# Re-cutting an attention kernel's token blocks from 3, 3, 3, 4 tiles to 3, 3, 4, 3

## The chip, the cores and the metric

The kernel runs on all 8 cores of one Trainium2 chip, each core working on its own part of the data. The metric is the device time in microseconds (us) of the slowest core; lower is better.

## What is computed

`x` has the shape (4, 32, 98, 384): batch 4, 32 time steps, 98 positions, 384 channels. It is normalised over groups of 12 channels (with the mean and variance over time and positions), goes through causal attention over the 32 time steps at each position with 12 heads of 32 channels, then through an output projection with a bias, and is added to the input:

```
xn   = groupnorm(x, 32 groups)
q, k, v = split(xn @ w_qkv.T)
attn = softmax(mask(q @ k.T * 32**-0.5))       # 32 x 32 per head and position
out  = x + (attn @ v) @ w_proj.T + b_proj
```

## The kernel before

Each core owns half a batch entry: 49 positions of 32 tokens, 1568 tokens. Four positions make a *tile* of 128 tokens; there are 13 tiles, numbered 0 to 12, and tile 12 (`LAST`) has only one position, 32 tokens. Tiles are gathered in four *blocks* of 3, 3, 3 and 4 tiles: 384, 384, 384 and 416 tokens (`BLOCKS`, `BLOCK_N`, `BLOCK_END`, L36 to L40). The block is the unit of loading x (one piece of `x_all` for each), of the q, k and output products, and of the stores.

**Products.** One *unit* is a 128-row result in one of four PSUM banks (`acc`), made by `product` (L315) with 9 matmuls: every fp32 operand is split into a high and a low part in fp32r, and three of the four part products are taken for each of three chunks of 128 channels. A matmul loads 128 columns of weights and then streams its other operand.

- `("k", b, e)` and `("q", b, e)`: the e-th third of k or q of block b. Each matmul streams the tokens of the block (L352); e goes from 0 to 2.
- `("v", t, 0)`: v of tile t (L347); each matmul streams 384 columns.
- `("y", b, e)`: the e-th third of the output projection of block b (L349); each matmul streams the tokens of the block. It waits until the attention outputs of the whole block are split: `o_split` at least `BLOCK_END[b]`.

A unit waits until the bank that it takes, used by the unit four places earlier, was read: for q, k and v by ScalarE (`keep`), for y by VectorE (`add_y`, L541, which adds the result and the bias to x in place).

**Attention.** It goes by pairs of tiles, in eight groups g = 0 to 7. In group g TensorE issues, in this order: the scores of tiles 2g and 2g+1 (`score`, L366), the products of probabilities and v of tiles 2g-3 and 2g-2 (`attend`, L385), then the units listed in `FILLS[g]`. Between a tile's scores and its attend stands a chain on the other engines:

- VectorE: `mask_and_peak` (L509, L511)
- GpSimd: `shift` (L661)
- ScalarE: `exponential`
- VectorE: `sum_and_invert` (L516 to L520)
- GpSimd: `normalise_p` (L668)
- VectorE: `turn_p` (a transpose, L528)

After an attend ScalarE takes the high part of its output (`split_hi`, L465) and VectorE the low part (`split_lo`, L535); both wait for both tiles of the pair. GpSimd also subtracts the bias from v (`bias_v`).

Every engine runs its list in a fixed order written by hand. VectorE's list for a group is: `mask_and_peak` of both new tiles; `split_lo` of the attended ones; `sum_and_invert` of the first new tile; `turn_p` of tile 2g-1; the first `add_y` of the group; `sum_and_invert` of the second new tile; the second `add_y`; `turn_p` of the first new tile; the remaining `add_y`.

**The units of each group**, by `FILLS`:

| group | scores | attends | units after them |
|---|---|---|---|
| 3 | 6, 7 | 3, 4 | v6, q and k of block 3 (4 units), v7 |
| 4 | 8, 9 | 5, 6 | v8, y(0,0), y(0,1), y(0,2), v9 |
| 5 | 10, 11 | 7, 8 | v10, y(1,0), y(1,1), v11 |
| 6 | 12 | 9, 10 | y(1,2), y(2,0), y(2,1), y(2,2) |
| 7 | none | 11, 12 | y(3,0), y(3,1), y(3,2) |

**Around it.** Ahead of the groups all of x is loaded in 12 pieces (the first four are the blocks, the others the half of the batch entry that another core owns, for the statistics). VectorE takes statistics of each piece (L566), ScalarE and GpSimd split the blocks into high and low parts (L472, L702), the weights are scaled and split, and q and k of block 0 are made. Queue SP stores a block when its third y unit was added (L301); for block 3 each third by itself (L306).

ScalarE's `keep` of a q or k unit waits on `scored`, so that it doesn't overwrite the buffer of two blocks earlier while that is still read. There are two buffers for q and k, three for the attention output (`OTS`).

Of the kernel before, what the change touches and what calls it, by code (L numbers as in the profile page):

```python
# [12 lines left out]
P = 128  # L13
B, T, N, C = 4, 32, 98, 384
HD = 32
H = C // HD
KC = C // P
# [15 lines left out]
OWN = N // 2  # L33
OWN_TOKENS = OWN * T
FULL = OWN // QUADS
BLOCKS = [3, 3, 3, 4]  # L36
NB = len(BLOCKS)
TILES = sum(BLOCKS)
BLOCK_N = [3 * P, 3 * P, 3 * P, 3 * P + T]
BLOCK_END = [3, 6, 9, TILES]  # L40
BLOCK_MAX = max(BLOCK_N)
assert FULL * QUADS + 1 == OWN and TILES == FULL + 1 and sum(BLOCK_N) == OWN_TOKENS


TILE = [(b, j * P, P) for b in range(NB) for j in range(3)] + [(NB - 1, 3 * P, T)]
LAST = TILES - 1

PIECE_W = [KC * n for n in BLOCK_N] + [1024, 1024, 512, 512, 480, 432, 384, 336]  # L50
assert sum(PIECE_W) == KC * N * T
# [20 lines left out]
def kq(b):  # L72
    return [(kind, b, e) for kind in "kq" for e in range(KC)]
# [7 lines left out]
ATTENDS = [[t for t in (2 * g - 3, 2 * g - 2) if 0 <= t < TILES] for g in range(GROUPS)]  # L81

FILLS = [[("v", 0, 0)] + kq(1) + [("v", 1, 0)],
         [("v", 2, 0)] + kq(2)[:4] + [("v", 3, 0)],
         [("v", 4, 0)] + kq(2)[4:] + kq(3)[:2] + [("v", 5, 0)],
         [("v", 6, 0)] + kq(3)[2:] + [("v", 7, 0)],
         [("v", 8, 0)] + [("y", 0, e) for e in range(KC)] + [("v", 9, 0)],
         [("v", 10, 0)] + [("y", 1, 0), ("y", 1, 1)] + [("v", 11, 0)],
         [("y", 1, 2)] + [("y", 2, e) for e in range(KC)],
         [("y", 3, e) for e in range(KC)]]  # L90
assert len(FILLS) == GROUPS
ORDER = PROLOGUE + sum(FILLS, [])
Y_ORDER = [u for u in ORDER if u[0] == "y"]
# [23 lines left out]
def done_count(unit):  # L117

    return ORDER.index(unit) + 1
# [12 lines left out]
def windowed_norm_attention_kernel(nc, x, w, b_proj, out):  # L132
    with ExitStack() as ctx:
        def sb(name, shape, dt=F32):
            return ctx.enter_context(nc.sbuf_tensor(name, shape, dt))

        def sem(name):
            return ctx.enter_context(nc.semaphore(name))
# [12 lines left out]
        v = [spare[:, 2 * KC * BLOCK_MAX + C * i:2 * KC * BLOCK_MAX + C * (i + 1)] for i in range(4)]  # L151
# [5 lines left out]
        pT_pair = [sb(f"pT_pair{i}", [P, H, PAIR, T]) for i in range(2)]  # L157
        oT = [[sb(f"oT_{s}{i}", [P, KC, max(BLOCK_N[i::OTS])], F32R) for s in ("hi", "lo")] for i in range(OTS)]
        peak = sb("peak", [P, 2, H])
# [35 lines left out]
        def v_of(t):  # L195

            return v[3 if t == LAST else t % 3]
# [40 lines left out]
        scored = sem("scored")  # L238
# [12 lines left out]
        def wait(eng, s, n):  # L251

            if n > 0:
                eng.wait_ge(s, n)
# [5 lines left out]
        def own_tokens(b):  # L260
            at = BIAS_N + sum(BLOCK_N[:b])
            return slice(at, at + BLOCK_N[b])

        def acc_of(unit):

            kind, i, _ = unit
            n = C if kind == "v" else BLOCK_N[i]
            first = BIAS_N if i == 0 and kind in "kq" else 0
            a = acc[ORDER.index(unit) % ACCS]
            return a[:, first:first + n], a[:, 0:first + n]  # L270

        def parts_of(tensor, first, n):

            return tensor[:, :, first:first + n].rearrange("p c (r n) -> p r c n", n=min(n, HALF))

        def o_parts(t):
            n, at = TILE[t][2], t % 2 * KC * HALF
            return o_bank[:, 0:max(1, n // HALF), at:at + KC * HALF].rearrange("p r (c n) -> p r c n", c=KC)[:, :, :, 0:min(n, HALF)]
# [31 lines left out]
        def _(pe):  # L310
# [4 lines left out]
            def product(unit):  # L315
# [11 lines left out]
                if kind == "y":  # L327

                    pe.wait_ge(o_split, BLOCK_END[i])
                    pe.wait_ge(wp_split, 1)  # L330
                if kind in "qkv":

                    pe.wait_ge(x_split, (TILE[i][0] if kind == "v" else i) + 1)
                    pe.wait_ge(mean_split, 1)
# [3 lines left out]
                for s, (xi, wi) in enumerate(PASSES):  # L338
                    for k in range(KC):
# [4 lines left out]
                        if kind == "v":  # L344
                            b, first, _ = TILE[i]
                            at = own_tokens(b).start + first
# [9 lines left out]
            def score(t):  # L356
                b, first, n = TILE[t]

                pe.wait_ge(kept, kept_count(("q", b, KC - 1)))
                wait(pe, masked, t // 2 * 2)  # L360
                for c in range(KC):
                    for q in range(n // T):
                        for r in range(PAIR):
                            at = slice(HALF * r, HALF * r + HALF)
                            to = t % 2 * KC * HALF + c * HALF
                            mm = pe.matmul(s_bank[T * q:T * q + T, r, to:to + HALF],  # L366
                                           qT[b % 2][at, c, first + T * q:first + T * q + T],
                                           k_pair[b % 2][at, c, first // T + q, :, :].rearrange("p s k -> p (s k)"),
                                           start=True, stop=True, tile_position=(HALF * r, T * q))
                mm.then_inc(scored, 1)  # L370

            def attend(t):
                n = TILE[t][2]

# [48 lines left out]
        @block.scalar  # L423
        def _(act):
            def keep(unit):
                kind, i, e = unit
                spot = ORDER.index(unit)
                act.wait_ge(acc_done, spot + 1)
                src = acc_of(unit)[0]
                if kind == "v":  # L430
                    if i == LAST:

                        for at in (slice(T, 2 * T), slice(2 * T, P)):
                            a = act.copy(v_bias[at, :], src[at])
                        a.then_inc(v_bias_kept, 1)
                    else:

                        wait(act, attended, i - 2)
                    n = TILE[i][2]
                    act.copy(v_of(i)[0:n, :], src[0:n]).then_inc(kept, 1)  # L440
                    return
                wait(act, scored, 3 * (i - 1))
                if kind == "q":
                    act.wait_ge(bias_kept, e + 1)
                    act.activation(qT[i % 2][:, e, 0:BLOCK_N[i]], src, ACT.Identity, bias=bias[:, e:e + 1]).then_inc(kept, 1)  # L445
                    return
                act.wait_ge(k_bias_kept, e + 1)
                for slot in range(PAIR):
                    a = act.activation(k_pair[i % 2][:, e, 0:BLOCK_N[i] // T, slot, :], src.rearrange("p (n k) -> p n k", k=T),  # L449
                                       ACT.Identity, bias=k_bias[:, e, slot:slot + 1], scale=parity[:, slot:slot + 1])  # L450
                a.then_inc(kept, 1)

            def exponential(t):
                n = TILE[t][2]
                act.wait_ge(shifted, t + 1)
                p = probs[t % 2][0:n]
                act.activation(p, p, ACT.Exp, scale=SCALE).then_inc(exped, 1)

            def split_hi(t):
                b, first, n = TILE[t]  # L460
                act.wait_ge(attended, t + 1 + t % 2)
                if b >= OTS:

                    act.wait_ge(acc_done, done_count(("y", b - OTS, KC - 1)))
                act.copy(parts_of(oT[b % OTS][0], first, n), o_parts(t)).then_inc(o_hi, 1)  # L465


            act.wait_ge(cleared, 1)
            act.activation(warm[:, :], zero[:, :], ACT.Exp)
            for b in range(NB):  # L470
                act.wait_ge(x_loaded[b], 16)
                act.copy(xs[0][:, :, own_tokens(b)], piece(x_all, b)).then_inc(x_hi, 1)  # L472

            act.wait_ge(rstd_ready, 1)
            for kind, k, at in W_STEPS:
                n = KINDS.index(kind)
                act.wait_ge(w_loaded[kind], 16)
                act.activation(ws[0][:, n, k, at], w_raw[:, n, k, at], ACT.Copy, scale=rstd[:, :]).then_inc(w_hi, 1)  # L478
            for unit in PROLOGUE:
                keep(unit)  # L480
            for g in range(GROUPS):
                units = [unit for unit in FILLS[g] if unit[0] != "y"]
                for t in ATTENDS[g]:
                    split_hi(t)
                for n in range(2):
                    for t in SCORES[g][n:n + 1]:
                        exponential(t)
                    for unit in units[n:n + 1]:
                        keep(unit)
                for unit in units[2:]:  # L490
                    keep(unit)
                if g == 1:

                    act.wait_ge(w_loaded["p"], 16)
                    act.copy(ws[0][:, 3, :, :], w_raw[:, 3, :, :]).then_inc(wp_hi, 1)
# [283 lines left out]
```

## Time and profile before

| what | value |
|---|---|
| median of 3 runs | 128.58 us (128.05 to 128.68) |
| the profiled execution's own time | 128.72 us |
| its span on the slowest core (core 6) | 127.0 us |
| spans of the eight cores | 123.6 to 127.0 us |
| mean granted clock | 0.987 on cores 0, 5 and 6 (spans of 126.5, 126.5 and 127.0 us), 1.000 on the other five |
| busy on core 6 | TensorE 105.6 us (83%), VectorE 75.7 (60%), GpSimd 60.1 (47%), ScalarE 51.7 (41%) |

The span runs from the first to the last instruction of a core. The time of an execution is the slowest core's with what lies around it, here 1.7 us more than the span. "Granted clock" is the share of TensorE's full clock that was granted: 1.00 is 2.4 GHz and 0.50 is 1.2 GHz. The chain is the work that ended last, followed back from the end through whatever released each step.

### The profile page before, as it was taken

How to read it: one execution, taken by the hardware profiler on the slowest of the kernel's cores; microseconds unless marked ns; L12 is line 12 of the kernel's file. 1: busy time of each engine (PE TensorE's matmuls, PEld its weight loads, DVE VectorE, ACT ScalarE, POOL GpSimd, SP SyncE). 2: the span in 40 equal slices, each digit the busy share in tenths (PEclk: the TensorE clock that was granted, in tenths of full speed). 3: DMA queues.
4: the chain of work that ended last, by engine and by line, in shares of the span. 5: the costliest groups of instructions: out<-in, count | busy, mean ns of one | idle time of the engine just before them, and what ended most of it. 6: DMA issues, size and time to landing. Idle time of an engine off the chain costs nothing.

```text
span 127.0 us, 3877 instructions; the slowest of 8 cores (123.6 to 127.0 us)
## 1 busy us (share of the span) xinstructions
PE 105.6 (83%) x1655; PEld 97.8 (77%) x1655; DVE 75.7 (60%) x164; ACT 51.7 (41%) x92; POOL 60.1 (47%) x63
## 2 busy tenths in 40 slices
PE   0010096899999999999999999999999999995990
PEld 0010052599989999999999999999999899993990
DVE  1096879588107910598095819921995899794122
ACT  4075200199654953377546556632701421401000
POOL 7469930310004960189089916940794487540000
PEclk9999999999999999999999999999999999999599
DMA  3999999910000000000000000000002200035013
GB/s 68 229 301 294 321 310 330 338 69 3 5 0 21 0 0 0 5 3 5 0 5 0 5 0 8 0 5 0 5 0 86 110 0 8 0 138 235 4 67 134
DMA packets 3377, 9.88 MB, mean 78 GB/s; under 512 B 512, under 2 KB 1440, under 8 KB 3360
## 3 DMA queue, kind: packets, MB, share of 16 engines
q1 hardware_dynamic: 3360, 9.64, 23.6%
q8 instruction: 13, 0.21, 0.7%
q14 instruction: 4, 0.03, 0.1%
HBM read 7.18 MB, written 2.41 MB: 75 GB/s over the span
## 4 chain that ended last, share of the span: by engine, by line
PE 77%; DMA 10%; DVE 4%; SPq 4%; issue 2%; POOL 0%; ACT 0%; DVEq 0%
PE acc L352 31%; PE acc L347 17%; PE acc L349 17%; DMA x_all<-in_x 10%; PE s_bank L366 6%; PE o_bank L385 6%; SPq L286 4%; DVE raw L566 2%; DVE mv L570 1%; DVE x_all L541 1%; POOL rstd L704 0%; DVE moments L582 0%; ACT w_hi L478 0%; PE o_bank L313 0%; DVE moments L577 0%
## 5 line engine op out<-in xcount | busy, mean ns | idle before, releaser
L661 POOL TENSOR_TENSOR probs<-probs,peak 128x384 f32<-128x384 f32 (+1 forms) x13 | 10.8, 834 | 35.2 <-DVE peak L511 35.2
L509 DVE TENSOR_TENSOR probs<-s_bank,mask 128x384 f32<-128x384 f32 (+1 forms) x13 | 7.2, 551 | 23.5 <-PE s_bank L366 23.4
L668 POOL TENSOR_TENSOR p_pair<-probs,inv_pair 128x768 f32<-128x768 f32 (+1 forms) x13 | 19.3, 1485 | 2.4 <-DVE inv_pair L520 1.3
L352 PE MATMUL acc<-x_hi,w_hi 128*128 128x384 f32 (+2 forms) x72 | 17.1, 345 | 0.3 <-ACT w_hi L478 0.3
L352 PE MATMUL acc<-x_hi,w_lo 128*128 128x384 f32 (+2 forms) x72 | 16.9, 343 | 0.0
L352 PE MATMUL acc<-x_lo,w_hi 128*128 128x384 f32 (+2 forms) x72 | 16.8, 341 | 0.0
L566 DVE BATCH_NORM_STATS2 raw<-x_all 128x6 f32<-128x384 f32 (+5 forms) x22 | 11.9, 594 | 7.3 <-DMA x_all<-in_x 7.3
L449 ACT ACTIVATE k_pair<-acc,k_bias,parity 128x384 f32<-128x384 f32 (+1 forms) x24 | 14.7, 673 | 3.7 <-PE acc L352 3.7
L394 PE MATMUL acc<-p_pair 128*128 128x384 f32 (+1 forms) x20 | 8.1, 544 | 8.0 <-DVE raw L566 8.0
L352 PEld LDWEIGHTS acc<-x_hi,w_hi 128*128 128x128 f32 x72 | 13.1, 188 | 1.1 <-issue 0.9
L674 POOL TENSOR_TENSOR x_all<-x_all,v_bias 128x384 f32<-128x384 f32 (+1 forms) x13 | 13.2, 1019 | 0.0
L352 PEld LDWEIGHTS acc<-x_lo,w_hi 128*128 128x128 f32 x72 | 13.2, 189 | 0.1
L352 PEld LDWEIGHTS acc<-x_hi,w_lo 128*128 128x128 f32 x72 | 13.1, 188 | 0.0
L528 DVE STREAM_TRANSPOSE pT_pair<-p_pair 128x768 f32<-128x768 f32 (+1 forms) x13 | 12.5, 965 | 0.0
L394 PEld LDWEIGHTS acc<-p_pair 128*128 128x128 f32 x20 | 3.8, 224 | 11.0 <-DVE raw L566 10.2
L440 ACT COPY x_all<-acc 128x384 f32<-128x384 f32 (+1 forms) x13 | 6.2, 475 | 13.5 <-PE acc L347 13.5
L465 ACT CAST oT_hi<-o_bank 128x384 fp32r<-128x384 f32 (+1 forms) x13 | 5.4, 464 | 14.7 <-PE o_bank L385 14.7
L541 DVE SCALAR_TENSOR_TENSOR x_all<-acc,b_in,x_all 128x384 f32<-128x384 f32 (+1 forms) x12 | 7.1, 601 | 6.0 <-PE acc L349 6.0
L702 POOL TENSOR_TENSOR x_lo<-x_all,x_hi 128x1152 fp32r<-128x1152 f32 (+1 forms) x4 | 9.5, 2403 | 2.6 <-ACT x_hi L472 2.6
L349 PE MATMUL acc<-oT_hi,w_hi 128*128 128x384 f32 (+1 forms) x36 | 9.2, 365 | 1.5 <-issue 1.5
L445 ACT ACTIVATE x_all<-acc,bias 128x384 f32<-128x384 f32 (+1 forms) x12 | 7.0, 587 | 7.5 <-PE acc L352 5.6
L347 PE MATMUL acc<-w_hi,x_hi 128*128 128x384 f32 x39 | 9.6, 354 | 0.0
(63 smaller groups left out, 178.6 us busy)
## 6 DMA issues: line engine op xcount, KB each, us to landing
w_raw<-in_w SPq DMA_DIRECT2D x4, 576.0 KB, 15.5
x_all<-in_x SPq DMA_DIRECT2D x3, 576.0 KB, 6.8
out<-x_all SPq DMA_DIRECT2D x3, 576.0 KB, 3.1
x_all<-in_x SPq DMA_DIRECT2D x2, 512.0 KB, 11.5
x_all<-in_x SPq DMA_DIRECT2D x1, 624.0 KB, 10.1
out<-x_all SPq DMA_DIRECT2D x3, 208.0 KB, 1.9
x_all<-in_x SPq DMA_DIRECT2D x2, 256.0 KB, 12.5
x_all<-in_x SPq DMA_DIRECT2D x1, 240.0 KB, 13.3
```

Of the source, the lines that this page charges most:

```text
L347: mm = pe.matmul(dst, xs[xi][:, k, at:at + P], ws[wi][:, 2, k, :], **flags)
L349: mm = pe.matmul(dst, ws[wi][:, 3, k, e * P:(e + 1) * P], oT[i % OTS][xi][:, k, 0:n], **flags)
L352: mm = pe.matmul(dst, ws[wi][:, KINDS.index(kind), k, e * P:(e + 1) * P], xs[xi][:, k, last - n:last], **flags)
L394: pe.matmul(acc[0][:, 0:wide], idle[:, 0:P], idle[:, 0:wide], start=True, stop=True)
L449: a = act.activation(k_pair[i % 2][:, e, 0:BLOCK_N[i] // T, slot, :], src.rearrange("p (n k) -> p n k", k=T), ACT.Identity, bias=k_bias[:, ...
L528: dve.transpose(pT_pair[t % 2][0:n].rearrange("p h s t -> p (h s t)"), p_pair[t % 2][0:n].rearrange("p h s k -> p (h s k)")).then_inc(p_re ...
L541: dve.scalar_tensor_tensor(dst, acc_of(unit)[0], b_in[:, e:e + 1], dst, ALU.add, ALU.add).then_inc(y_added, 1)
L566: dve.bn_stats(raw[:, STATS_AT[i] + n, :], x_all[:, at:at + wide // parts]).then_inc(raw_done, 1)
L661: pool.tensor_tensor(p, p, peak[0:n, t % 2, :].unsqueeze(2).to_broadcast([n, H, T]), ALU.subtract).then_inc(shifted, 1)
L668: pool.tensor_tensor(p_pair[t % 2][0:n], probs[t % 2][0:n].unsqueeze(2).to_broadcast([n, H, PAIR, T]), inv_pair[0:n, t % 2].unsqueeze(3).t ...
L674: pool.tensor_tensor(v_of(t)[0:n, :], v_of(t)[0:n, :], v_bias[0:n, :], ALU.subtract).then_inc(v_biased, 1)
L702: pool.tensor_tensor(xs[1][:, :, at], piece(x_all, b), xs[0][:, :, at], ALU.subtract).then_inc(x_split, 1)
```

## The change

The blocks become 3, 3, 4 and 3 tiles: 384, 384, 512 and 288 tokens. Block 2 is now tiles 6 to 9, block 3 tiles 10 to 12. The units are spread anew:

- each of groups 1 and 2 makes one half (k, then q) of block 2
- groups 3 and 4 one half of block 3 each, with one y unit of block 0 behind it
- group 5 the last y unit of block 0 and two of block 1
- group 6 the last of block 1 and two of block 2
- group 7 starts with y(2,2), and then makes the three y units of block 3

The wait in `keep` is written by `BLOCK_END`. Its numbers stay what they were: 3 for block 2, 6 for block 3, and none for blocks 0 and 1.

```diff
-BLOCKS = [3, 3, 3, 4]
+BLOCKS = [3, 3, 4, 3]
-BLOCK_N = [3 * P, 3 * P, 3 * P, 3 * P + T]
-BLOCK_END = [3, 6, 9, TILES]
+BLOCK_N = [3 * P, 3 * P, 4 * P, 2 * P + T]
+BLOCK_END = [3, 6, 10, TILES]
-TILE = [(b, j * P, P) for b in range(NB) for j in range(3)] + [(NB - 1, 3 * P, T)]
+TILE = [(b, j * P, min(P, BLOCK_N[b] - j * P)) for b in range(NB) for j in range(BLOCKS[b])]
 FILLS = [[("v", 0, 0)] + kq(1) + [("v", 1, 0)],
-         [("v", 2, 0)] + kq(2)[:4] + [("v", 3, 0)],
-         [("v", 4, 0)] + kq(2)[4:] + kq(3)[:2] + [("v", 5, 0)],
-         [("v", 6, 0)] + kq(3)[2:] + [("v", 7, 0)],
-         [("v", 8, 0)] + [("y", 0, e) for e in range(KC)] + [("v", 9, 0)],
-         [("v", 10, 0)] + [("y", 1, 0), ("y", 1, 1)] + [("v", 11, 0)],
-         [("y", 1, 2)] + [("y", 2, e) for e in range(KC)],
-         [("y", 3, e) for e in range(KC)]]
+         [("v", 2, 0)] + kq(2)[:3] + [("v", 3, 0)],
+         [("v", 4, 0)] + kq(2)[3:] + [("v", 5, 0)],
+         [("v", 6, 0)] + kq(3)[:3] + [("y", 0, 0), ("v", 7, 0)],
+         [("v", 8, 0)] + kq(3)[3:] + [("y", 0, 1), ("v", 9, 0)],
+         [("v", 10, 0), ("y", 0, 2), ("y", 1, 0), ("y", 1, 1), ("v", 11, 0)],
+         [("y", 1, 2), ("y", 2, 0), ("y", 2, 1)],
+         [("y", 2, 2)] + [("y", 3, e) for e in range(KC)]]
@@ def keep(unit):
-                wait(act, scored, 3 * (i - 1))
+                if i >= 2:
+                    act.wait_ge(scored, BLOCK_END[i - 2])
```

## Rows read from the trace of the kernel before

**Rows 1.** Span and mean granted clock of each core.
```profile
core 2: 124.9 us, clock 1.000
...
core 6: 127.0 us, clock 0.987
```

**Rows 2.** The chain on core 6 in order of time: start, length, what.
```profile
39.91 9.49 PE acc L352 x54
...
78.63 6.85 PE acc L352 x36
...
87.06 1.21 PE s_bank L366 x85
88.27 1.13 PE o_bank L385 x78
89.40 1.77 PE acc L347 x9
...
99.17 0.26 issue
...
105.06 1.57 PE acc L347 x9
...
108.14 6.45 PE acc L349 x36
114.58 0.97 PE o_bank L385 x69
115.56 1.55 issue
117.11 6.90 PE acc L349 x27
```

**Rows 3.** The timeline of core 6 behind its last attends.
```profile
115.63 0.62 ACT L465 CAST oT_hi<-o_bank 128x384 fp32r<-128x384 f32 x2 [5.91 <-PE o_bank L385]
116.29 0.72 DVE L535 TENSOR_TENSOR oT_lo<-o_bank,oT_hi 128x384 fp32r<-128x384 f32 x2 [1.05 <-ACT oT_hi L465]
```

**Rows 4.** The chain on core 2, its end.
```profile
115.02 1.55 issue
116.57 5.33 PE acc L349 x27
```

**Rows 5.** Stretches of core 6: length, busy time of five engines, granted clock, DMA, GB/s.
```profile
25.00:112.00 87.00, 86.45 (x1518) 83.45 (x1518) 54.78 (x108) 44.76 (x84) 45.75 (x42) 1.00 0.04 14
...
118.00:119.00 1.00, 1.00 (x5) 0.95 (x4) 0.00 (x0) 0.00 (x0) 0.00 (x0) 0.50 0.00 0
...
125.50:126.00 0.50, 0.00 (x0) 0.00 (x0) 0.00 (x0) 0.00 (x0) 0.00 (x0) 1.00 0.92 353
```

**Rows 6.** The timeline of core 6 around 22.6 us, loads of 128 columns.
```profile
22.58 0.52 PEld L394 LDWEIGHTS acc<-p_pair 128*128 128x128 f32 x4
```

**Rows 7.** VectorE's timeline on core 6 in group 4.
```profile
93.25 0.57 DVE L541 SCALAR_TENSOR_TENSOR x_all<-acc,b_in,x_all 128x384 f32<-128x384 f32 x1
...
94.93 0.60 DVE L541 SCALAR_TENSOR_TENSOR x_all<-acc,b_in,x_all 128x384 f32<-128x384 f32 x1
95.46 0.96 DVE L528 STREAM_TRANSPOSE pT_pair<-p_pair 128x768 f32<-128x768 f32 x1
```

**Rows 8.** The timeline of core 6 in group 6, behind attends 9 and 10.
```profile
109.07 1.02 DVE L535 TENSOR_TENSOR oT_lo<-o_bank,oT_hi 128x384 fp32r<-128x384 f32 x2 [0.81 <-ACT oT_hi L465]
109.57 0.54 PEld L349 LDWEIGHTS acc<-oT_hi,w_hi 128*128 128x128 f32 x3
```

**Rows 9.** Groups of instructions, by shape, core 6: busy, mean ns of one, idle before.
```profile
L541 DVE SCALAR_TENSOR_TENSOR x_all<-acc,b_in,x_all 128x416 f32<-128x416 f32 x3 | 1.9, 650 | 5.7 <-PE acc L349 5.7
L449 ACT ACTIVATE k_pair<-acc,k_bias,parity 128x384 f32<-128x384 f32 x18 | 10.8, 665 | 1.4 <-PE acc L352 1.3
L449 ACT ACTIVATE k_pair<-acc,k_bias,parity 128x416 f32<-128x416 f32 x6 | 3.9, 697 | 2.4 <-PE acc L352 2.4
```

**Rows 10.** The waits on core 6: in total, times, longest.
```profile
POOL rstd L704 <- DVE var L616: 7.2, 1, 7.2
```

## The prediction

> **What bounds the kernel now.** I looked first at the cores [rows 1]. Core 6 is the slowest with 127.0 us and a mean granted clock of 0.987; cores 0 and 5 have the same clock and 126.5 us. The other five have 1.000, and the longest of them, core 2, takes 124.9 us. So the cores that set the time have lost something on TensorE's clock that the others have not.
>
> The chain of waits in order of time says where [rows 2]. From about 25 us to 115.56 us it runs through TensorE almost without a break: products, scores, attends. One idle time of 0.26 us stands at 99.17. The stretch from 25 to 112 us has TensorE busy for 86.45 of 87 us at a granted clock of 1.00, the 2.4 GHz level [rows 5]. VectorE is busy for 54.78 us of it and GpSimd for 45.75 us, so neither is the limit on average. TensorE's own work is.
>
> The end is different. After the last attends (114.58 and 0.97 long) TensorE idles for 1.55 us, and then makes the three y units of block 3, 27 matmuls, in 6.90 us [rows 2]. The timeline shows what fills the idle time: ScalarE copies the high parts of tiles 11 and 12 (0.62 us from 115.63), VectorE makes the low parts (0.72 us from 116.29, so until 117.01), and at 117.11 the matmuls go on [rows 3]. There is no other unit left that could run in this time, because all that is left belongs to block 3.
>
> The matmuls behind it are slow on core 6. From 118 to 119 us the granted clock is 0.50, the 1.2 GHz level, with TensorE busy all the time [rows 5]. On core 2, with the same 1.55 us of idle time, the same 27 matmuls take 5.33 us [rows 4]. So the fall of the clock costs 6.90 - 5.33 = 1.57 us on core 6, and it comes right behind the only long idle time that TensorE has after 25 us. It doesn't come on every core.
>
> **The work of TensorE.** 54 matmuls over 384 tokens took 9.49 us, 175.7 ns each; 36 over 416 tokens took 6.85 us, 190.3 ns each [rows 2]. That is 0.457 ns for a column. Carried on, a matmul of 512 columns takes 234 ns and one of 288 takes 132 ns. A unit has 9: 2.11 us for 512 and 1.19 us for 288, against 1.58 and 1.71 us. Blocks 2 and 3 have nine units each (q, k, y). Before: 9 x (1.58 + 1.71) = 29.6 us. After: 9 x (2.11 + 1.19) = 29.7 us. The columns are the same in number, so on a straight line this term is nothing.
>
> The 288-column unit is off the straight line if loading its 128 columns of weights takes longer than streaming 288. The nearest rows bound it from both sides. Four such loads behind one another took 0.52 us in the stretch around 22.6 us [rows 6], 0.13 us each at most, which is no more than the 132 ns. The other bound is the spacing at 384 columns, 175.7 ns, where a load hid: (175.7 - 132) x 81 matmuls = 3.5 us lost. Below nothing it can't go by much, as the columns have to be streamed. I take nothing, because the row of the loads is the nearer one (the same load, with less streaming behind it). The Trainium skill ("TensorE: Matmul & The Clock Gate", LDWEIGHTS) puts a load at its columns divided by 1.2 GHz; by it this load would take an estimated 107 ns and stay hidden as well, while the spacing at 384 columns alone would allow 175.7 ns and the loss of 3.5 us.
>
> **The gap at the end.** y(2,2) now stands behind the last attends. Its condition is `o_split` at least 10, which is tile 9, attended in group 6; so it can start at once. The first unit behind attends takes 1.77 us against 1.57 us for another of the same size [rows 2], so y(2,2) takes 2.11 + 0.20 = 2.31 us. What y(3,0) waits for is as long as before, as tiles 11 and 12 keep their sizes: 1.55 us. VectorE's list has the two `split_lo` before the `add_y` of this group, so nothing stands before them. The wait is covered with 0.76 us to spare: **-1.55 us**. All eight cores gain it.
>
> **The clock.** With the idle time gone, TensorE goes from attends to dense units as in groups 1 to 6. In these, about 2.3 us of scores and attends [rows 2] stand between products, and none lowered the clock [rows 5]. So I expect 2.4 GHz to the end: **-1.57 us** on core 6, nothing on core 2.
>
> **The tail.** The last `add_y` falls from 416 to 288 columns. At 384 it takes 0.57 to 0.60 us [rows 7], at 416 0.65 us [rows 9], so about 0.50 us at 288: **-0.15 us**. The last store falls from 208 to 144 KB. The engines moved 353 GB/s in its busiest half microsecond [rows 5], so 64 KB less is **-0.18 us**. The store of block 2 is new here: 768 KB, issued once y(2,2) is added, some 3.1 us after the attends. At that rate it moves for 2.2 us and lands before the last small store is issued, 2.31 + 3 x 1.19 + 0.5 = 6.4 us after them.
>
> **A new tight place in group 6.** Before, y(2,0) needed tile 8 and could always start. Now it needs tile 9, and only y(1,2) stands between. VectorE starts the two low parts at 109.07 [rows 8]; the first is done half of 1.02 us later, at 109.6. TensorE began to load weights for the second unit at 109.57 [rows 8]. Both meet. If nothing is late this costs 0 to 0.1 us: **+0.1 us**. If ScalarE or VectorE were a microsecond late it would cost that microsecond.
>
> **The late adds of groups 3 and 4.** y(0,0) is now next to last in group 3, behind three units of block 3, and y(0,1) likewise in group 4. VectorE can't pass them: behind `add_y` stand `sum_and_invert` of tile 7 and `turn_p` of tile 6, and behind them `mask_and_peak` of tile 8. GpSimd's `normalise_p` of tile 7 and its `shift` of tile 8 follow from these. After y(0,0) is finished VectorE needs, by group 4 of before, the time from 93.25 to 96.42 without the second add (94.93 to 95.46), so 3.17 - 0.53 = 2.64 us [rows 7], and attend 6 can start. TensorE gets to attend 6 after v7, the scores and attend 5: 1.57 + 1.21 + 0.56 = 3.34 us [rows 2]. That leaves 0.65 us, so nothing is lost. `mask_and_peak` of tile 8 finds its scores 2.78 us after y(0,0) and VectorE free at 2.7 us. Group 4 with tile 8 has the same sums. In group 5 the adds are early units again.
>
> **Steps hidden elsewhere.** Units of 512 tokens make ScalarE's two copies for k longer: 665 and 697 ns at 384 and 416 [rows 9], 1 ns for a column, so about 0.79 us at 512, 1.6 us for a unit, under TensorE's 2.11 us. At 288 they are 2 x 0.57 = 1.14 us, under 1.19 us, with four banks to even it out. If the banks ran out it would cost up to 0.1 us a unit. In the load phase, x pieces 2 and 3 hold 768 and 432 KB in place of 576 and 624: the sum is the same, so the later pieces land as before, and their splitting has 7.2 us of GpSimd's wait for the variance as cover [rows 10]. The number in `keep`'s wait is unchanged. The store of block 0 moves from the end of group 4, where the 0.26 us idle time stood beside it [rows 2], to group 5; I take nothing for it and keep 0.26 us either way for the range.
>
> **Sum.** -1.55 - 1.57 - 0.15 - 0.18 + 0.10 = -3.35 us on core 6: a span of 127.0 - 3.35 = 123.65 us. Core 2 comes to 124.9 - 1.78 = 123.1 us, so core 6 stays the slowest. The profiled execution took 128.72 us, 0.14 us more than the median of 128.58 us. 128.58 - 3.35 gives **125.2 us**, 2.6% less.
>
> **Rivals.**
>
> 1. *The clock falls anyway.* Some shorter idle time or the attends themselves bring it to 1.2 GHz on one of the late cores. For it: five cores had the same idle time and no fall, so the idle time alone doesn't decide. Against it: no fall in 87 us of scores and attends. Only the 1.57 us stay lost: 126.8 us.
> 2. *The weight load bounds the units of 288.* For it: no row has a unit below 384. Against it: the row of the loads. At the full bound it gives back 3.5 us: 128.7 us, no change; halfway, 127.0 us.
> 3. *The late adds starve the attends (slower).* If VectorE needs over 0.65 us more than 2.64 us behind y(0,0) and y(0,1), attends 6 and 8 wait in the middle of the kernel. The place is before attend 6 and attend 8; each idle time as long as today's last one (1.55 us) with a fall of the clock behind it (1.57 us) costs 3.1 us. Two of them are 6.2 us against a gain of 3.35 us: 131.5 us. It decides from about 1.7 us of loss at each place. Against it: VectorE's row for just this sequence.
> 4. *The time is moved and not saved.* Tile 9's low part is late for y(2,0), as GpSimd and VectorE still work on tiles 11 and 12, and TensorE idles there as it did at the end, 1.55 us, with the same fall of the clock: 128.2 us, no change. Against it: in the trace the low parts of tiles 9 and 10 start as soon as ScalarE has copied.
>
> **Chances.** The forecast 0.72 (124.4 to 126.0 us), rival 1 0.12, rival 2 0.05, rival 3 0.06, rival 4 0.05. The range 124.4 to 127.2 us takes in the forecast, rival 1 and the lower half of rival 2, over 8 in 10. Its low end is the sum with 0.1 and 0.26 us more gained and as much again for the spread of the runs. What a measurement of this kernel can tell from no change is about 0.5%, 0.6 us. Faster by more: the forecast, rival 1 and half of rival 2, 0.87. Within it: half of rival 2 and rival 4, 0.07. Slower: rival 3, 0.06.
>
> **What the changed profile would show.** After the last attends no idle time on TensorE; the low parts of tiles 11 and 12 done 0.7 to 0.8 us before y(3,0) starts; granted clock 1.00 to the end on all cores; spacing of about 234 and 132 ns in units of 512 and 288; turn of tile 6 done about 0.6 us before attend 6; y(2,0) at most 0.1 us late. I am wrong if the 288 units are spaced by more than 140 ns, if the clock still falls, or if TensorE idles ahead of attend 6, attend 8 or y(2,0).

## The result and the profile after

The change makes the kernel slower: 131.48 us against 128.62 us, medians of four runs each side by side. The ratio is 1.0221, with a 95% interval of 1.018 to 1.0262. The forecast was 125.2 us.

The profiled execution took 131.47 us, 129.8 us of it the span of core 7. First the spans and mean granted clocks of two cores after the change, against [rows 1].

```profile
core 0: 126.8 us, clock 1.000
...
core 7: 129.8 us, clock 0.987
```

The other six have 126.2 to 128.0 us, and seven of the eight have a granted clock of 0.998 or more. They are slow all the same. So the clock isn't the main loss. The chain says what is. These are rows of core 0's chain after the change (start, length, what), from the q units of group 2 to the end; they answer to [rows 2]. Numbers in the text for the kernel before that no group holds are from its trace.

```profile
64.80 6.28 PE acc L352 x27
...
72.65 1.19 PE s_bank L366 x82
73.84 0.62 PE o_bank L385 x41
74.46 0.84 issue
75.30 0.69 PE o_bank L385 x43
75.99 1.77 PE acc L347 x9
...
84.51 1.17 PE s_bank L366 x82
85.68 0.65 PE o_bank L385 x45
86.33 1.80 issue
88.13 0.67 PE o_bank L385 x37
...
90.56 3.60 PE acc L352 x27
...
98.47 0.63 PE o_bank L385 x45
99.10 1.92 issue
101.02 0.64 PE o_bank L385 x37
...
117.16 0.97 PE o_bank L385 x69
118.14 5.87 PE acc L349 x36
...
124.03 0.52 DVE x_all L542
```

Two things are to be seen. The end came out as forecast: after the last attends 36 matmuls follow in 5.87 us with no idle time, where before there were 1.55 us of it and then 27 matmuls [rows 2, 3]. But TensorE now idles in groups 3, 4 and 5, for 0.84, 1.80 and 1.92 us, 4.56 us in all. Before it idled once there, for 0.26 us on core 6 [rows 2] and for 0 to 0.54 us on the others. Each idle time stands in the middle of the attends, between two matmuls of the same line, and the profile puts it down to "issue": TensorE waited for nothing that the profile shows. All eight cores have the three (0.56 to 1.11, 1.52 to 1.80, 1.37 to 1.92 us).

On core 7 the third one is followed by a fall of the clock. Its chain there, and a stretch of it (length, busy time of five engines, granted clock, DMA share, GB/s):

```profile
100.56 1.92 issue
102.48 0.69 PE o_bank L385 x37
103.17 3.18 PE acc L347 x9
```

```profile
104.00:105.00 1.00, 1.00 (x5) 1.00 (x4) 0.90 (x2) 0.49 (x2) 0.03 (x1) 0.50 0.00 0
```

The v unit that takes 1.77 us elsewhere takes 3.18 us here, at a granted clock of 0.50, the 1.2 GHz level: 1.41 us more. No core has lost it at the end any more.

**Where the idle time comes from.** Core 0's timeline of group 4 answers whether VectorE was late with the turn of tile 6. (Start, busy time, what, and in brackets the idle time before it.)

```profile
84.45 0.97 DVE L529 STREAM_TRANSPOSE pT_pair<-p_pair 128x768 f32<-128x768 f32 x1
...
85.51 0.82 PE L385 MATMUL o_bank<-pT_pair,x_all 64*32 64x64 f32 x54
...
88.13 0.67 PE L385 MATMUL o_bank<-pT_pair,x_all 64*32 64x64 f32 x42 [1.80 <-issue]
```

The turn of tile 6 is done at 85.42, before the attends even start. The idle time begins at 86.33 behind the 54th of the 96 matmuls of the two attends. Each attend has 48, so it stands six matmuls inside attend 6 and not ahead of it, and no operand is missing. What the core moves at this time, from the page's list of DMA queues and two windows of core 0:

```profile
q8 instruction: 13, 0.21, 0.7%
```

```profile
85.25:85.50 0.25, 0.25 (x40) 0.25 (x23) 0.17 (x1) 0.00 (x0) 0.25 (x1) 1.00 0.32 66
86.50:87.00 0.50, 0.00 (x0) 0.00 (x0) 0.50 (x2) 0.00 (x0) 0.06 (x1) 1.00 0.00 0
```

No load or store is under way, yet 66 GB/s in a quarter of a microsecond, 16.5 KB, move at 85.25. That is one of the thirteen transfers of the queue of instructions: 0.21 MB / 13 = 16 KB each. TensorE's stream has 1655 matmuls, 1655 weight loads and some 112 instructions that only wait, about 3,420. 0.21 MB over them is about 62 bytes for one, and 256 of them make a block of 16 KB.

So I numbered TensorE's instructions (matmuls, weight loads and waits) in the order of the trace. The three idle times stand ahead of numbers 1725, 2236 and 2749 on all eight cores. The distances are 511 and 513, two blocks of 256. The 0.26 us of before [rows 2] stood ahead of 2750: the same place in the stream, in other work. After the change a transfer of 16 KB begins 0.3 to 1.7 us ahead of each idle time and takes 0.9 to 1.4 us. Each time TensorE goes on 1.2 to 1.6 us after the transfer has ended, on every core. Before, the transfer began 1.9 to 2.5 us ahead of the short idle time.

The theory is this. TensorE's instructions come in blocks of 256, and the next block is asked for when TensorE's queue passes into the current one. In units of products this is early enough: 18 to 20 instructions last 1.2 to 2.1 us. In scores and attends it isn't: 384 instructions last about 2.3 us, so a block lasts 1.3 to 1.4 us. Where a block begins inside the scores, the one behind it is needed in the middle of the attends and is late. The change moved the beginnings of blocks, because it moved units from one group to another. This table is worked out from the instruction numbers; the place is counted in instructions from the first of the group's scores. The idle times are those of core 6 before and core 0 after.

| kernel | place in groups 2, 3, 4, 5 | idle time in them, us |
|---|---|---|
| before | 0, 4, 8, 35 | 0, 0, 0, 0.26 |
| after | 20, 44, 49, 54 | 0, 0.84, 1.80, 1.92 |

The Trainium skill ("Runtime: NRT & Kernel Launch", Instruction fetch mechanics) has the same mechanism: a FIFO refilled in blocks of 16 KiB or 256 instructions, the next one fetched while the current one runs. The thirteen transfers and the distances of 511 and 513 agree. It calls the cost of a crossing mostly hidden, as instructions go out more slowly than they come in; here 256 went out in 1.3 us and the cost was up to 1.92 us.

### The profile page after: what moved, and what is told of

Same layout as the page of the kernel before. It is cut to its first block, busy times and chain, and to the rows that moved or that the text cites. A ratio compares the mean times of both kernels' runs of the same rounds, so it can differ in the third digit from the quotient of the medians.

```text
span 129.8 us, 3875 instructions; the slowest of 8 cores (126.2 to 129.8 us)
## 1 busy us (share of the span) xinstructions
PE 106.6 (82%) x1655; PEld 95.0 (73%) x1655; DVE 74.9 (58%) x163; ACT 51.3 (40%) x92; POOL 60.0 (46%) x63
## 4 chain that ended last, share of the span: by engine, by line
PE 79%; DMA 10%; issue 4%; SPq 2%; DVE 2%; POOL 0%; ACT 0%
PE acc L352 30%; PE acc L347 18%; PE acc L349 15%; DMA x_all<-in_x 10%; PE o_bank L385 6%; PE s_bank L366 6%; PE acc L394 4%; SPq L286 2%; DVE raw L567 1%; POOL rstd L705 0%; DVE x_all L542 0%; ACT w_hi L479 0%; PE o_bank L313 0%; DVE var L617 0%; DVE group L615 0%
## 5 line engine op out<-in xcount | busy, mean ns | idle before, releaser
L352 PE MATMUL acc<-x_hi,w_hi 128*128 128x386 f32 (+3 forms) x72 | 17.1, 344 | 0.3 <-ACT w_hi L479 0.3
L352 PE MATMUL acc<-x_lo,w_hi 128*128 128x386 f32 (+3 forms) x72 | 16.9, 342 | 0.0
L352 PE MATMUL acc<-x_hi,w_lo 128*128 128x386 f32 (+3 forms) x72 | 16.8, 342 | 0.0
L450 ACT ACTIVATE k_pair<-acc,k_bias,parity 128x384 f32<-128x384 f32 (+2 forms) x24 | 14.7, 672 | 3.0 <-PE acc L352 2.7
L567 DVE BATCH_NORM_STATS2 raw<-x_all 128x6 f32<-128x512 f32 (+4 forms) x21 | 11.7, 614 | 7.2 <-DMA x_all<-in_x 7.2
L352 PEld LDWEIGHTS acc<-x_hi,w_hi 128*128 128x128 f32 x72 | 12.6, 188 | 1.6 <-issue 0.9
L352 PEld LDWEIGHTS acc<-x_lo,w_hi 128*128 128x128 f32 x72 | 12.7, 189 | 0.8
L542 DVE SCALAR_TENSOR_TENSOR x_all<-acc,b_in,x_all 128x384 f32<-128x384 f32 (+2 forms) x12 | 7.3, 617 | 10.2 <-PE acc L349 10.2
L352 PEld LDWEIGHTS acc<-x_hi,w_lo 128*128 128x128 f32 x72 | 12.6, 188 | 0.8
L385 PE MATMUL o_bank<-pT_pair,x_all 64*32 64x64 f32 (+1 forms) x600 | 8.9, 223 | 4.6 <-issue 4.6
L385 PEld LDWEIGHTS o_bank<-pT_pair,x_all 64*32 64x32 f32 (+1 forms) x600 | 7.3, 105 | 5.5 <-issue 5.4
L703 POOL TENSOR_TENSOR x_lo<-x_all,x_hi 128x1152 fp32r<-128x1152 f32 (+2 forms) x4 | 9.6, 2399 | 3.6 <-ACT x_hi L473 3.5
L446 ACT ACTIVATE x_all<-acc,bias 128x384 f32<-128x384 f32 (+2 forms) x12 | 7.1, 588 | 8.6 <-PE acc L352 6.7
```

Source lines behind the costliest of these rows:

```text
L352: mm = pe.matmul(dst, ws[wi][:, KINDS.index(kind), k, e * P:(e + 1) * P], xs[xi][:, k, last - n:last], **flags)
L385: mm = pe.matmul(o_bank[HD * h:HD * h + HD, r, to:to + wide], v_of(t)[at, head * HD:(head + 1) * HD], pT_pair[t % 2][at, head, :, :].rearr ...
L567: dve.bn_stats(raw[:, STATS_AT[i] + n, :], x_all[:, at:at + wide // parts]).then_inc(raw_done, 1)
L703: pool.tensor_tensor(xs[1][:, :, at], piece(x_all, b), xs[0][:, :, at], ALU.subtract).then_inc(x_split, 1)
```

## Experiments

The edits are against the kernel after (names with a) or the kernel before (names with b). A wait that is already met is an instruction of TensorE's that asks for nothing, so a number of them ahead of its first work shifts the beginnings of all blocks behind it. Every kernel computes the whole reference. A ratio is against the kernel before on the same chip; the chips differ from one experiment to another, so ratios compare better than times.

**Shift the blocks after the change.** If the places decide, 48 more instructions ahead must bring the gain back. If VectorE's late adds decide, they change nothing.

```diff
+            for _ in range(48):
+                pe.wait_ge(member_ready, 3)
+                pe.wait_ge(idle_cleared, 1)
```

> The changed kernel with 48 more TensorE instructions (waits that are already met) ahead of its first matmul, so that every later instruction stands 48 places further on in its 256-instruction block. Fetch theory: the three idle times of 0.8 to 1.9 us inside the attends of groups 3, 4 and 5 go, about 4.6 us with 0.2 us for each restart and the clock's fall behind the third: 125 to 126 us, no idle time over 0.3 us. Late-add theory (VectorE's queue behind y(0,0) and y(0,1)): the added instructions change nothing on VectorE, 131.5 us stays.

124.24 us (124.14 to 124.39), against before 0.9664 (0.9606 to 0.9723), below the expected 125 to 126 us. The places are now 28 instructions ahead of the scores of group 2, 4 ahead in group 3, and 1 and 6 behind in groups 4 and 5. In the chain of its slowest core, core 2, attends run through:

```profile
84.62 1.17 PE s_bank L366 x82
85.80 1.05 PE o_bank L385 x74
...
96.54 1.07 PE o_bank L385 x77
...
113.11 0.97 PE o_bank L385 x69
114.08 5.87 PE acc L349 x36
```

There is no idle time in any group, and the clock is 0.998 or more on all cores. The two waits of a turn of the loop are one instruction of the stream: the first lines of the pages give 3875 instructions for a core of after and 48 more here.

```profile
span 129.8 us, 3875 instructions; the slowest of 8 cores (126.2 to 129.8 us)
```

```profile
span 122.7 us, 3923 instructions; the slowest of 8 cores (121.2 to 122.7 us)
```

**The same number of instructions against the kernel before.** If padding itself helped, it would help here.

> The kernel before with the same 48 added instructions that took 7 us off the changed one. Fetch theory: there is only the 0.26 us idle time of group 5 to take away, so 128.1 to 128.6 us. If the added instructions helped in another way (a later or earlier start, the clock): several us less here too.

128.58 us (127.66 to 129.25), 0.9969 (0.993 to 1.0007). No change that can be told, and no idle time inside the attends of any core. What 48 waits gain, they gain by the place alone.

**Make the kernel before slow.** 210 more instructions bring its blocks to 46, 50, 54 and 81 instructions behind the beginnings of the scores, near those of after: 104 waits ahead of the first matmul and 106 behind it.

```diff
+            for _ in range(104):
+                pe.wait_ge(member_ready, 3)
+                pe.wait_ge(idle_cleared, 1)
...
+            for _ in range(106):
+                pe.wait_ge(member_ready, 3)
+                pe.wait_ge(idle_cleared, 1)
```

> The kernel before, its blocks and spread untouched, with 210 more TensorE instructions in the load phase (104 ahead of the first matmul, 106 behind it). The starts of blocks then fall 46, 50, 54 and 81 instructions into the scores of groups 2 to 5, as in the changed kernel. Fetch theory: idle times of 1 to 2 us inside the attends of groups 2, 3, 4 and 5, in all 5 to 7 us: 133 to 136 us. Late-add theory, or any theory in which the new block sizes are the cause: the kernel before stays at 128.6 us (up to 0.3 us more if the waits delay the first matmul).

147.25 us (145.71 to 150.73), far more than expected. Its chain, slowest core:

```profile
34.26 9.98 PE acc L352 x54
...
72.95 2.17 issue
...
87.58 1.65 issue
...
101.94 1.65 issue
...
115.86 2.36 issue
```

The idle times are where and as large as expected. But the first product started at 34.26 us in place of some 25 us, because the many waits held up what TensorE does ahead of it (in the trace they go out one every 0.11 us), and that is 9 us that has nothing to do with the question. The total is thus no test; the rows are. So the same was done again with 52 small fp32 matmuls. Each is two matmuls and two weight loads in the trace (1759 of each in place of 1655), so they are 208 instructions: places 48, 52, 56 and 83.

```diff
+            for _ in range(26):
+                pe.matmul(acc[0][0:64, 0:64], idle[:, 0:64], idle[:, 0:64], start=True, stop=True)
...
+            for _ in range(26):
+                pe.matmul(acc[0][0:64, 0:64], idle[:, 0:64], idle[:, 0:64], start=True, stop=True)
```

> The kernel before with 208 more TensorE instructions (52 matmuls of 64 columns, their results never read), in place of b_pad210's waits, which delayed the first product by 9 us. The starts of blocks fall 48, 52, 56 and 83 instructions into the scores of groups 2 to 5. Fetch theory: idle times of 1.5 to 2.5 us inside the attends of groups 2 to 5, 7 to 8 us in all, and falls of the clock behind some of them: 136 to 140 us if the first product comes as early as before. Any theory of block sizes or late adds: 128.6 us.

140.14 us (138.85 to 142.72), 1.0813 (1.0717 to 1.0908). The chain:

```profile
26.95 10.26 PE acc L352 x54
...
66.19 1.50 issue
...
80.15 1.65 issue
...
94.49 1.64 issue
```

The first product starts at 24.5 to 26.9 us on the eight cores, against 23.8 to 25.4 us before, so it is held up little. Idle times of 1.50, 1.65 and 1.64 us stand in groups 2 to 4, a fourth of 2.36 us in group 5. So the kernel before, with its blocks of tokens and its order unchanged, loses 8% by 208 instructions put ahead. The four idle times are 7.2 us of the 11.2 us; the gap at the end is still there as before, and what remains is the later first product and the clock, whose mean was 0.938 to 0.974 on the cores of the profiled execution. What each of these two took was not measured by itself.

Both kernels with some 210 more instructions show 14 transfers of 16 KB on their pages where all others show 13.

**Half the shift.** 24 waits in place of 48 bring the places to 20, 25 and 30 in groups 3 to 5.

> As a_pad48 with half the added instructions: the starts of blocks fall 20, 25 and 30 instructions into the scores of groups 3, 4 and 5 in place of 44, 49 and 54. Fetch theory: the kernel before lost 0.26 us at 35, so at most 0.2 us at each: 125 to 126 us. Late-add theory: 131.5 us.

126.21 us (125.77 to 126.41), 0.9812 (0.9749 to 0.9875). Groups 4 and 5 are free of idle time as expected. Group 3 is not:

```profile
76.08 1.19 issue
```

It is 0.91 to 1.46 us on the eight cores, though its place of 20 is the best of the three. So the place alone doesn't set the loss.

**The rival: late adds.** The forecast's third rival put idle time ahead of attends 6 and 8, because y(0,0) and y(0,1) are late units of groups 3 and 4. Here they come early; every number of instructions stays.

```diff
-         [("v", 6, 0)] + kq(3)[:3] + [("y", 0, 0), ("v", 7, 0)],
-         [("v", 8, 0)] + kq(3)[3:] + [("y", 0, 1), ("v", 9, 0)],
+         [("v", 6, 0), ("y", 0, 0)] + kq(3)[:3] + [("v", 7, 0)],
+         [("v", 8, 0), ("y", 0, 1)] + kq(3)[3:] + [("v", 9, 0)],
```

> The changed kernel with y(0,0) and y(0,1) moved ahead of the three units of block 3 in groups 3 and 4, so that VectorE gets them 3.6 us earlier. The number of TensorE's instructions ahead of each attend stays the same. Late-add theory: the idle times of groups 3 to 5 go, 126 to 127 us. Fetch theory: they stay where they are, 131.0 to 132.0 us.

132.15 us (131.54 to 132.26), 1.0281 (1.0207 to 1.0356). The idle times of core 3 in it:

```profile
74.36 0.84 issue
86.25 1.93 issue
99.22 1.92 issue
```

They stand ahead of the same instructions as after the change, on all eight cores, and are about as long (0.84 to 1.11, 1.38 to 2.20 and 1.65 to 1.92 us). The rival falls. The time is 0.7 us more, and in the profiled execution five cores have a clock of 0.987 in place of one. Behind the third idle time, of 1.92 us on six of these cores, four of the six fall; after the change it was one of the four cores with 1.92 us. So whether the clock falls is not set by the length alone.

**The new blocks with the old numbers of units.** Blocks of 3, 3, 4, 3 tiles, y(2,2) behind the last attends, but groups 1 to 5 with the units of before.

```diff
-         [("v", 2, 0)] + kq(2)[:3] + [("v", 3, 0)],
-         [("v", 4, 0)] + kq(2)[3:] + [("v", 5, 0)],
-         [("v", 6, 0)] + kq(3)[:3] + [("y", 0, 0), ("v", 7, 0)],
-         [("v", 8, 0)] + kq(3)[3:] + [("y", 0, 1), ("v", 9, 0)],
-         [("v", 10, 0), ("y", 0, 2), ("y", 1, 0), ("y", 1, 1), ("v", 11, 0)],
+         [("v", 2, 0)] + kq(2)[:4] + [("v", 3, 0)],
+         [("v", 4, 0)] + kq(2)[4:] + kq(3)[:2] + [("v", 5, 0)],
+         [("v", 6, 0)] + kq(3)[2:] + [("v", 7, 0)],
+         [("v", 8, 0)] + [("y", 0, e) for e in range(KC)] + [("v", 9, 0)],
+         [("v", 10, 0)] + [("y", 1, 0), ("y", 1, 1)] + [("v", 11, 0)],
```

> Blocks of 3, 3, 4 and 3 tiles, but the units spread over groups 0 to 5 in the same numbers as before (2, 0 and 0 units of block 3 moved back), and only y(2,2) put behind the last attends. Every attend up to group 6 then has as many TensorE instructions ahead of it as in the kernel before. Fetch theory: the starts of blocks fall 0, 4, 8 and 35 instructions into the scores, as before, so only the 0.26 us idle time stays, and the gain that was predicted comes: 3.3 us less than before, 125.0 to 126.0 us. If units of 512 and 288 tokens themselves made the changed kernel slow: 130 us or more.

125.9 us (125.48 to 125.98), 0.9752 (0.9711 to 0.9794), with the idle time of before left in group 5 on three cores (up to 0.55 us). That is 2.5% less, and the forecast gave 2.6% to the whole change. With 24 waits ahead as well, the idle time goes on all cores:

> a_oldspread with 24 added instructions: the start of a block moves from 35 to 11 instructions into the scores of group 5, and those of groups 2 to 4 to 16 to 24 ahead of them. Fetch theory: the idle time of 0.3 to 0.6 us in group 5 goes and nothing else changes: 0.3 to 0.8 us less than a_oldspread's 125.9 us, 125.1 to 125.6 us. With that the two ways to spread the units differ by no more than chance from a_pad48.

124.79 us (124.43 to 125.23), 0.9741 (0.9698 to 0.9783). The time is below the expected range, but on another chip; the two ratios don't differ beyond chance, so the gain of this step shows in the trace and not in the time.

**Between the places.** 12 and 40 waits ahead: places 32, 37, 42, and 4, 9, 14.

> 12 added instructions: blocks start 32, 37 and 42 instructions into the scores of groups 3, 4 and 5. Fetch theory, from the kernels so far (none at 30, 0.26 us at 35, 1.5 to 1.8 us at 49, 1.4 to 1.9 us at 54): idle times of about 1.1 us in group 3 (its wait, as in a_pad24), 0.3 to 0.7 us in group 4 and 0.8 to 1.3 us in group 5, 127 to 129 us.

127.98 us (127.41 to 128.78), 0.9978 (0.9942 to 1.0013). Core 0 idles for 0.86, 0.33 and 0.31 us:

```profile
75.18 0.86 issue
...
87.12 0.33 issue
...
98.49 0.31 issue
```

The eight cores have 0.86 to 1.54, 0.33 to 0.62 and 0.31 to 0.86 us. The time is in the expected range; in group 5 most cores idle for less than the expected 0.8 to 1.3 us.

> The changed kernel with 40 added instructions in place of 48. The starts of blocks fall 4, 9 and 14 instructions into the scores of groups 3, 4 and 5 (with 48 they fall 4 ahead of, 1 and 6 into them). In a_pad24 only group 3 kept an idle time, 1.19 us, although its block starts earlier in the scores than those of groups 4 and 5. Theory of the held-up run-ahead: the first score of group 3 waits until q(2,2) is read from its bank, 0.2 us before v5 starts to end, and TensorE's queue can't reach a block that starts behind this wait before that; so 4 instructions behind it are as bad as 20: an idle time of 1.0 to 1.4 us in attend 4, none in groups 4 and 5, 125.2 to 126.2 us. If only the distance into the scores counts: no idle time, 124.2 us as with 48.

124.37 us (124.19 to 124.5), 0.971 (0.9672 to 0.9748), no idle time. I had expected one in group 3, because there the block begins behind the scores' first wait. It doesn't: the transfer began 2.5 us ahead of the block's first instruction. Four instructions behind a wait can be reached by the queue while the wait is not met; 20 and 32 could not.

**What holds up the queue in group 3.** With 24 waits ahead the transfer of that block began at 73.71 on core 0. The scores of group 3 wait until ScalarE has read the bank of q(2,2), the second to last unit of group 2:

```profile
71.95 0.69 ACT L449 ACTIVATE x_all<-acc,bias 128x512 f32<-128x512 f32 x1 [1.41 <-PE acc L352]
```

It ended at 72.64, 1.07 us ahead of the transfer (1.04 to 1.08 us on the eight cores). If it is this read that the queue waits for, v4 behind the three q units, not ahead of them, should free it: the same instructions, the same place.

```diff
-         [("v", 4, 0)] + kq(2)[3:] + [("v", 5, 0)],
+         kq(2)[3:] + [("v", 4, 0), ("v", 5, 0)],
```

> a_pad24 (126.21 us, idle time of 1.19 us in group 3, blocks starting 20 instructions into its scores) with v4 moved behind q(2,0) to q(2,2) in group 2. The number of instructions ahead of every score stays the same, but the bank of q(2,2) is now read one v unit (1.6 us) earlier, so that the first score of group 3 no longer waits late. If this wait keeps TensorE's queue from asking for the next block in time: the idle time of group 3 goes, 124.1 to 124.8 us. If it is the place in the block alone: 126.2 us stays. If GpSimd's later bias of v4 holds something up: a new idle time in group 2 or 3 ahead of an attend's first matmul.

124.95 us (124.51 to 125.06), 0.9681 (0.9638 to 0.9725). The idle time is gone on all cores: the attends of group 3 are one row of the chain. The transfer begins 1.2 to 1.4 us ahead of the block's first instruction, where before this edit it began 0.24 us behind it.

```profile
75.42 1.03 PE o_bank L385 x74
```

**The clock at the end.** In the kernel before, two matmuls of 384 columns that nobody reads fill part of the 1.55 us.

```diff
+                if unit == ("y", NB - 1, 0):
+                    for _ in range(2):
+                        pe.matmul(dst[:, 0:C], idle[:, 0:P], idle[:, 0:C], start=True, stop=True)
```

> The kernel before with two matmuls of 384 fp32 columns, never read, put ahead of y(3,0)'s wait, so that TensorE is busy for about 1.3 us of the 1.55 us in which it waits for the last low parts. The wait itself stays. Clock theory (the idle time brings the fall): the granted clock stays at 1.00 on all cores, and the slowest core gains 1.57 us: 127.0 to 127.4 us. If the fall comes from something else (the attends, the stores): 128.6 us with cores at 0.987.

127.56 us (127.19 to 128.1), 0.9891 (0.9841 to 0.9941), just above the expected 127.0 to 127.4 us. Core 6, chain and a window of the last matmuls:

```profile
113.80 1.49 PE acc L329 x4
...
115.30 5.37 PE acc L352 x27
```

```profile
116.00:118.00 2.00, 2.00 (x12) 1.99 (x11) 0.65 (x1) 0.00 (x0) 0.00 (x0) 1.00 0.00 0
```

No core falls to 0.50 while these matmuls run: they take 5.36 or 5.37 us on all eight, in place of 6.90 on core 6 [rows 2]. So the idle time did bring the fall of the clock, and filling it takes that loss away without making the work shorter.

## Why the prediction was wrong

**What held.** The gap: y(2,2) and the units of block 3 take 5.87 us together with no idle time, against 2.31 + 3 x 1.19 = 5.88 us forecast. The two spacings: 3.60 us for 27 matmuls of 288 columns is 133 ns (132), 6.28 us at 512 is 233 ns (234); the weight load is no bound, so rival 2 falls. The last add took 0.52 us (0.50). ScalarE's copies for k took 774 ns at 512 columns (790). y(2,0) follows y(1,2) without idle time: 27 matmuls in 5.94 us. The turn of tile 6 was done 0.6 us before attend 6. The clock didn't fall at the end; b_fillgap shows that it was the idle time that brought it there. And a_oldspread, which has all these parts, comes to 125.9 us, with the forecast at 125.2.

Two small terms were off. The last store was to give 0.18 us; from the end of the last add to the end of the span core 6 took 2.3 us before and core 0 2.2 us after, so it gave some 0.1 us. And the time to spare ahead of attend 6 is, by the forecast's own rows, 3.34 - 2.64 = 0.70 us, not 0.65. Neither decides anything.

**The step that failed** is the one on the idle time of 0.26 us: the store of block 0 "moves from the end of group 4, where the 0.26 us idle time stood beside it [rows 2], to group 5; I take nothing for it and keep 0.26 us either way for the range". The row was read by what stood beside it. A window of core 6 in the kernel before, 2 us ahead of that idle time, shows the same 16.5 KB under way. The store was in fact running in the idle time, as the second row shows:

```profile
97.00:97.25 0.25, 0.25 (x3) 0.16 (x1) 0.00 (x0) 0.00 (x0) 0.00 (x0) 1.00 0.23 66
...
99.00:99.50 0.50, 0.24 (x23) 0.10 (x16) 0.47 (x2) 0.00 (x0) 0.00 (x0) 1.00 0.52 194
```

So that trace alone leaves both causes. b_pad48 tells them apart: on its core 6 the same store runs through the attends of group 5 (97.97 to 99.03), and TensorE is busy all the time.

```profile
98.00:99.00 1.00, 1.00 (x97) 0.91 (x79) 0.95 (x2) 0.00 (x0) 0.00 (x0) 1.00 0.69 258
```

So the idle time was not the store's. It was the visible edge of a supply of instructions that was just in time, with places 0, 4, 8 and 35. With this goes a step that isn't written out, that scores and attends are as long after as before: a term put at nothing without a reason. By the change those of groups 3, 4 and 5 got idle times of 0.84, 1.80 and 1.92 us.

The sum by the measured terms, on core 0: +4.56 us of idle time - 0.26 - 1.55 - 0.13 (last add) = +2.6 us against a core that had no fall of the clock. From its first row of 54 matmuls (L352) to the end core 0 takes 124.55 - 23.89 = 100.7 us after. Before, core 6 with its fall took 124.68 - 25.44 = 99.2 us, so without the 1.57 us 97.7 us. That is 2.6 of a difference of 3.0 us. The rest is in the attends around each idle time: those of groups 3, 4 and 5 are busy for 3.9 us in all, against 3.5 us on core 6 before. On core 7, which sets the time, 1.41 us of clock come on top, and its first product starts 1.5 us later than core 0's, as late as core 6's before. In a_pad48 the same stretch is 120.49 - 25.23 = 95.3 us, 4.0 less than core 6 before: 1.55 + 1.57 + 0.26 + 0.13 = 3.5 us of it are terms of the forecast and the idle time; the rest is about 0.1 us in each stretch of scores and attends (1.17 + 1.05 against 1.21 + 1.13 [rows 2]).

**The third rival** had the sign, and about the place and the time (131.5 us forecast, 131.48 measured), but not the cause. It put the idle time ahead of attends 6 and 8, on VectorE's late adds, with a fall of the clock behind each. a_yfirst took the late adds away, and the idle times stayed. That the numbers met is chance: three idle times in place of two, and a fall of the clock on one core in place of two falls.

**Rival 1** (the clock falls anyway) came in part: it fell on core 7. But it fell behind an idle time of 1.92 us that the forecast didn't have, not behind a shorter one or the attends, and in a_pad48, without idle times, no core lost it there. Rival 4 did not come.

**What stays open.** The number of instructions that TensorE's queue is ahead of its work was not measured by itself: 4 behind an unmet wait is within it and 20 is not. So the table of places doesn't give each idle time; 49 instructions cost 1.80 us on core 0 and 44 cost 0.84. The time from the end of a transfer to the first instruction of the block, 1.2 to 1.7 us at the idle times of these traces, is a remainder and no row shows what fills it. Nor does any run here tell why some cores lower the clock behind an idle time of 1.5 to 1.9 us and others don't.

## What to carry to other kernels

A kernel that issues hundreds of short instructions in a few microseconds on one engine can be bound by the fetching of its instructions, and where its blocks fall then counts as much as any order of work. Look for "issue" inside a run of equal matmuls and for a small transfer on the instruction queue ahead of it, and count instructions: the same place in every core, and distances in whole blocks, are the sign. Before judging a new order by its time, run it with a few dozen met waits ahead too; here the same kernel was 2.2% slower or 3.4% faster than before by 48 of them.

## What the runs showed of the hardware

- TensorE's instructions come in transfers of 16 KB, 256 instructions each, of 0.9 to 1.5 us in the kernels before and after. In a_pad24 the transfer held up by a wait began 1.07 us after the wait was met, and in none of the fourteen traces did a block run sooner than 1.2 us after its transfer had ended; in a_pad48 and a_pad40, which have no idle time, it was 1.9 us or more. From the start of a transfer to the first instruction were 2.2 to 2.8 us at the idle times after the change. With the 1.07 us that makes an estimated 3.2 to 3.9 us from the asking to the first instruction, against 1.3 us that a block of scores and attends lasts.
- A wait that is met is not free ahead of the first work: it goes out every 0.11 us in the trace. 210 of them delayed the first product by some 9 us (b_pad210), while 48 fitted into the load phase: the first product came at 23.6 to 25.2 us on the eight cores (a_pad48), against 23.8 to 25.4 us before.
- An idle time of 1.55 us behind the attends brought the clock from 2.4 to 1.2 GHz on three cores of eight (before). One of 1.92 us did so on one of the four cores that had it after the change, and on four of six in a_yfirst.
- The spacing of matmuls is straight in the columns from 288 (133 ns) over 384 (176 ns) and 416 (190 ns) to 512 (233 ns), 0.45 ns for a column.
